# Attention of an eight-sequence tower: maxima from three product terms on row halves, side work in short pieces, GpSimd in another order

### Which function is being tuned?

```python
# tower of 8 layers of two convolutions, then:
q1, k1, q2, k2, v = heads(...)                    # 8 sequences of 512 tokens, 8 heads of 16 features
a1 = softmax(q1 @ k1.T / 4)                       # map 1, 512 x 512 for each head
a2 = softmax(q2 @ k2.T / 4)                       # map 2
o  = (a1 - lam * a2) @ v
h  = h + (groupnorm(o) * gn_w + gn_b) @ out_w.T + out_b
# then the router: top 6 of 64 experts for each token, at most 768 tokens to an expert,
# the experts' gated products, and shared experts; the result is added to h
```

### What does the change do?

The maxima are taken from scores of three of the six product terms (48 rows). The rows of map 2 are laid out anew, so that its three terms stand at rows 64 to 111, its other three at 16 to 63, and its two maxima at rows 0 and 1; rows 2 to 15 are zero. Outside the first group the units alternate between the maps, and two are issued together at each even unit. VectorE's side work is cut into pieces at more units. GpSimd scatters 10, 9 and 5 at a time, none of them before the fourth part is split; it does the first part of the next batch before it waits for the scatters.

```diff
+MAX_TERMS = 3
+MAXIMA_AT = (KT, 0)
+K_ROWS = (KM, 64 + MAX_TERMS * HD)
+def term_row(m, k):
+    return k * HD if m == 0 else (64 + k * HD if k < MAX_TERMS else (k - MAX_TERMS + 1) * HD)
...
-        M_BANK = [u % 3 for u in range(UNITS - 1)] + [1]
-        M_BACK = [4, 2, 4] + [3] * (UNITS - 4) + [2]
+        def scores_at(t, g, s):
+            return (s // 8, s % 8) if (t, g) == (0, 0) else (s % 2, s // 2)
...
-            sp.wait_ge(consts_ready, 2).then_inc(sp_passed, 1)
-            for p in range(2):
-                for j in (1, 3):
-                    sp.dma_start(stack[p][j][KT:KM]...  # rows of ones; now behind the loads of first()
...
+                sp.wait_ge(stack_cleared, 4).then_inc(sp_passed, 1)
                 load_stack(0, 2, 0)
...
                     if has(t, g, "M"):
-                        if g == 0 and u % 8 == 0:
-                            for j in (0, 1) if u == 0 else (2, 3):
-                                pe.wait_ge(loaded[j], 16 * TERMS * (t + 1))
-                        m = 4 * UNITS * t + UNITS * g + u
-                        if not (isinstance(m, int) and m < 3):
-                            pe.wait_ge(max_ready, m - M_BACK[u] + 1)
-                        mp_, h, q = u // 8, 2 * g + (u // 4) % 2, u % 4
-                        pe.matmul(ps_m[M_BANK[u]][:], stack[par][2 * mp_][0:KT, h, q * P:(q + 1) * P],
-                                  stack[par][2 * mp_ + 1][0:KT, h, :], start=True, stop=True
-                                  ).then_inc(mxmm_done, 1)
+                        if (t, g) == (0, 0):
...
+                            slots = (u,)
+                        else:
+                            if g == 0 and u == 0:
+                                for j in range(4):
+                                    pe.wait_ge(loaded[j], 16 * TERMS * (t + 1))
+                            slots = (u, u + 1) if u % 2 == 0 else ()
+                        if slots:
+                            m = 4 * UNITS * t + UNITS * g + slots[-1]
+                            if m >= 3:
+                                pe.wait_ge(max_ready, m - 2)
+                        for s in slots:
+                            m = 4 * UNITS * t + UNITS * g + s
+                            mp_, i = scores_at(t, g, s)
+                            h, q = 2 * g + i // 4, i % 4
+                            r = 64 * mp_
+                            pe.matmul(ps_m[m % 3][:], stack[par][2 * mp_][r:r + MAX_TERMS * HD, h, q * P:(q + 1) * P],
+                                      stack[par][2 * mp_ + 1][r:r + MAX_TERMS * HD, h, :], start=True, stop=True
+                                      ).then_inc(mxmm_done, 1)
...
-                        pe.matmul(ps_e[u % 2][:], stack[p][2 * m_ + 1][0:KM, h, c * P:(c + 1) * P],
-                                  stack[p][2 * m_][0:KM, h, :], start=True, stop=True).then_inc(smm_done, 1)
+                        pe.matmul(ps_e[u % 2][:], stack[p][2 * m_ + 1][0:K_ROWS[m_], h, c * P:(c + 1) * P],
+                                  stack[p][2 * m_][0:K_ROWS[m_], h, :], start=True, stop=True).then_inc(smm_done, 1)
...  ScalarE
-                        for j, when in enumerate(((1, 5), (1, 12), (2, 1), (2, 8))):
+                        for j, when in enumerate(((1, 5), (1, 12), (2, 3), (2, 9))):
                             if (g, u) == when:
                                 middle(b, j)
...
-                        if (g, u) == (3, 10):      # xn
+                        if (g, u) == (3, 12):
...
-                        if (g, u) == (0, 13):      # exponentials of the router
+                        if (g, u) == (1, 1):
...  GpSimd
                 if g == 1:
+                    if F:
+                        take_rest(t + 1, 0)
+                        low(t + 1, 0)
                     if earlier and routed_to_slots(t - 3):
                         pool.wait_ge(scattered, 16 * QT * TOPK * (t - 2)).then_inc(pool_passed, 1)
                         pool.memset(freed[:], 0.0).then_inc(rows_free, 1)
                     if F:
-                        take_rest(t + 1, 0)
-                        low(t + 1, 0)
                         take_rest(t + 1, 1)
                         low(t + 1, 1)
                         take_rest(t + 1, 2)
-                cuts = (0, 4, 10, 15, 19)
+                cuts = (0, 4, 10, 10, 19)
                 if g == 2:
                     if F:
                         low(t + 1, 2)
-                    if sent:
-                        scatter(t - 2, par, *cuts[0:2])
-                    if F:
                         take_rest(t + 1, 3)
                         low(t + 1, 3)
                     if sent:
-                        scatter(t - 2, par, *cuts[1:3])
+                        scatter(t - 2, par, cuts[0], cuts[2])
...  VectorE
             def first():
-                stats(0)
+                for part in range(3):
+                    stats(0, part)
+                for p in range(2):
+                    for j in (2, 3):
+                        dve.memset(stack[p][j][0:32], 0.0).then_inc(stack_cleared, 1)
...
-                    if u == 3 and has(t, g, "Mprev"):
-                        split_rows(mn)
-                    if u == 10 and has(t, g, "Xprev"):
+                    if u in (3, 4) and has(t, g, "Mprev"):
+                        split_rows(mn, u - 3)
+                    if u in (10, 11, 12) and has(t, g, "Xprev"):
...
```

More of the change, by code:

```diff
@@ L578, in attention @@
          shifted_ready, prob_exp, r_chain, mask_ready, rank_done, rows_out, slots_ready, scattered,
-         macc_ready, t_chain2, rows_free, mask_cleared, picks_kept) = [sem(n) for n in names]
+         macc_ready, t_chain2, rows_free, stack_cleared, mask_cleared, picks_kept) = [sem(n) for n in names]
         stored = [sem(f"stored{j}") for j in range(4)]
@@ L653, in first @@
                 keep_parts(0, 3)
+                sp.wait_ge(stack_cleared, 4).then_inc(sp_passed, 1)
                 load_stack(0, 2, 0)
                 load_stack(0, 3, 0)
+                sp.wait_ge(consts_ready, 2).then_inc(sp_passed, 1)
+                for p in range(2):
+                    for j in (1, 3):
+                        sp.dma_start(stack[p][j][MAXIMA_AT[j // 2]:MAXIMA_AT[j // 2] + 2].rearrange("a h (n c) -> a (h n) c", c=P),
+                                     ones[0:KM - KT, :].unsqueeze(1).to_broadcast([KM - KT, HEADS * QT, P])
+                                     ).then_inc(ones_rows, 16)
             def step(t, g, par):
@@ L1138, in _, with stats @@
             dve.memset(freed[:], 0.0).then_inc(rows_free, 2)
[L1140 to L1144, removed]
+            def stats(b, part):
+                if part == 0:
+                    dve.wait_ge(htok_ready, b + 1)
+                if part < 2:
+                    for q in (2 * part, 2 * part + 1):
+                        last = dve.bn_stats(fstats[:, q, :], htok[:, q, :])
+                    if part == 1:
+                        last.then_inc(f_stats, 1)
+                    return
                 dve.wait_ge(f_stats, b + 1).then_inc(dve_passed, 1)
@@ L1157, in first, with split_rows @@
             def first():
-                stats(0)
+                for part in range(3):
+                    stats(0, part)
+                for p in range(2):
+                    for j in (2, 3):
+                        dve.memset(stack[p][j][0:32], 0.0).then_inc(stack_cleared, 1)
                 for j in range(4):
                     take_rest(0, j)
-            def split_rows(n):
+            def split_rows(n, part):
+                src = psB[0:UNITS, 0:P]
+                if part == 1:
+                    dve.wait_ge(mp_chain, n + 1)
+                    dve.tensor_tensor(mp[:, 1, :], src, mp[:, 0, :], ALU.subtract).then_inc(rows_ready, 1)
+                    return
                 dve.wait_ge(nm_turned, n + 1)
@@ L1166, in split_rows, with output @@
                     dve.wait_ge(rows_stored, 16 * n)
-                src = psB[0:UNITS, 0:P]
                 dve.tensor_copy(mp[:, 0, :], src).then_inc(mp_chain, 1)
[L1169 to L1174, removed]
+            def output(n, gg, part):
                 o = psB[:].rearrange("p (q j c) -> p q j c", q=QT, j=4)
[L1176 to L1186, removed]
+                if part == 0:
+                    dve.wait_ge(o_turned, n + 1)
+                    dve.reciprocal(rsum[:], o[:, :, :, HD]).then_inc(o_chain, 1)
+                    dve.wait_ge(o_chain, 3 * n + 1)
+                    dve.tensor_tensor(rsum[:, :, 2:4], rsum[:, :, 2:4],
+                                      neglam[:, 2 * gg:2 * gg + 2].unsqueeze(1).to_broadcast([P, QT, 2]), ALU.mult
+                                      ).then_inc(o_chain, 1)
+                elif part == 1:
+                    dve.wait_ge(o_chain, 3 * n + 2)
+                    dve.tensor_tensor(on[:], o[:, :, :, 0:HD], rsum[:].unsqueeze(3).to_broadcast([P, QT, 4, HD]),
+                                      ALU.mult).then_inc(o_chain, 1)
```

(89 more changed lines are left out.)

28 lines of the change are left out of this document (13 added, 15 removed).

### Where does the old version spend its time?

How to read it: one execution, slowest core, us unless ns; L and a number is a source line. 1 busy time by engine, 2 the same in 40 slices (tenths; PEclk the granted TensorE clock), 3 DMA queues, 4 the chain that set the end, 5 groups by cost and what they waited for, 6 DMA issues and landing times. The chain is left out here.

```text
span 1478.5 us, 26463 instructions
## 1 busy us (share of the span) xinstructions
PE 1325.4 (90%) x8628; PEld 818.5 (55%) x8628; DVE 1007.7 (68%) x2231; ACT 695.0 (47%) x1330; POOL 536.1 (36%) x607
## 2 busy tenths in 40 slices
PE   6999999999984799888898989788399999999994
PEld 5999999999981223333333333222256555544442
DVE  6566666666651778988797888694267775577775
ACT  3433443344332367777686767567144444222221
POOL 2211121112103412466767676544100000377774
PEclk9999999999995799999999999899599999999997
DMA  7960000000005354361716254300278888567898
GB/s 213 407 243 1 0 0 0 0 0 0 0 2 108 68 83 89 54 138 46 142 38 125 67 90 92 62 10 6 72 280 283 283 283 279 171 189 189 185 174 93
DMA packets 99821, 168.82 MB, mean 114 GB/s; under 512 B 20143, under 2 KB 61494, under 8 KB 96534
## 3 DMA queue, kind: packets, MB, share of 16 engines
q1 hardware_dynamic: 90518, 152.18, 36.5%
q0 software_dynamic: 9216, 15.58, 7.0%
HBM read 95.97 MB, written 74.97 MB: 116 GB/s over the span
## 5 line engine op out<-in xcount | busy, mean ns | idle before, releaser
L1197 DVE TENSOR_REDUCE nm<-ps_m 128x1 f32<-128x512 f32 x512 | 328.4, 682 | 83.3 <-PE ps_m L754 80.6
L937 ACT ACTIVATE ex<-ps_e 128x512 f32<-128x512 f32 x512 | 288.3, 597 | 121.4 <-PE ps_e L769 119.1
L754 PE MATMUL ps_m<-stack 96*128 96x512 bf16 x512 | 200.9, 397 | 48.1 <-DVE nm L1197 29.5
L1779 POOL DMA_INDIRECT got<-expert_out,idx x144 | 142.6, 990 | 260.5 <-DMA expert_out<-yt 216.9
L769 PE MATMUL ps_e<-stack 98*128 98x512 bf16 x512 | 197.3, 387 | 13.5 <-ACT ex L937 10.8
L209 PE MATMUL y<-conv_w,X 128*128 (+1 forms) x1536 | 183.1, 276 | 0.0
L209 PE MATMUL y<-conv_w,hidden 128*128 (+1 forms) x1536 | 182.0, 275 | 0.0
L209 PEld LDWEIGHTS y<-conv_w,X 128*128 128x128 f32 x1536 | 177.9, 193 | 0.0
L161 POOL TENSOR_TENSOR X<-X,gb 128x512 f32<-128x512 f32 x64 | 66.4, 1038 | 306.0 <-PE y L209 306.0
L209 PEld LDWEIGHTS y<-conv_w,hidden 128*128 128x128 f32 x1536 | 176.6, 192 | 0.0
L1064 POOL DMA_INDIRECT dispatched<-R,sidx x144 | 142.2, 987 | 62.1 <-issue 52.0
(11 more groups left out here) (208 smaller groups left out, 1966.7 us busy)
## 6 DMA issues: line engine op xcount, KB each, us to landing
dispatched<-zrow SPq DMA_DIRECT2D x48, 512.0 KB, 5.8
stack<-parts_scratch SPq DMA_DIRECT2D x192, 128.0 KB, 6.1
rows<-dispatched SPq DMA_DIRECT2D x32, 768.0 KB, 5.2
expert_out<-yt SPq DMA_DIRECT2D x32, 768.0 KB, 3.8
gates_spread<-dense_gates SPq DMA_DIRECT2D x128, 128.0 KB, 3.6
parts_scratch<-parts SPq DMA_DIRECT2D x32, 384.0 KB, 2.8
wgu<-in_experts_gu SPq DMA_DIRECT2D x64, 128.0 KB, 2.0
wdn<-in_experts_down SPq DMA_DIRECT2D x64, 64.0 KB, 1.8
```

Of the source, the lines that this page charges most:

```text
L754: pe.matmul(ps_m[M_BANK[u]][:], stack[par][2 * mp_][0:KT, h, q * P:(q + 1) * P], stack[par][2 * mp_ + 1][0:KT, h, :], start=True, stop=Tru ...
L937: act.activation(ex[:, 4 * (c % 2) + u % 4, :], ps_e[u % 2][:], ACT.Exp, scale=float(HD) ** -0.5).then_inc(exp_done, 1)
L1197: dve.tensor_reduce(nm[:, g % 2, u:u + 1], ps_m[M_BANK[u]][:], AX.X, ALU.max, negate=True).then_inc(max_ready, 1)
L1779: pool.indirect_dma_start(got[m % NG][:, k, :], None, dram["rows_y"], bass.IndirectOffsetOnAxis(ap=idx[:, m, k:k + 1], axis=0)).then_inc(g ...
```

### What were the times without the change?

| | us |
|---|---|
| median of 3 runs (1477.49 to 1482.46) | 1479.0 |
| the profiled execution | 1480.27 |
| its span in the trace | 1478.5 |

### What was expected?

It took TensorE's in-order holds to make VectorE wait, with GpSimd's loop limiting the gain: 1479 - 8 (six scattering batches) - 10 (two batches before) + 3 (start) = 1464 us, range 1441 to 1484.

### Did it help?

Change in run time: +3.1%.

| | us |
|---|---|
| after, median of 4 runs (1520.77 to 1523.21) | 1521.96 |
| before, median over the runs of the same series | 1478.78 |
| ratio, 95% interval | 1.0306 [1.0273, 1.0338] |
| the profiled execution of after, its span | 1522.44, 1519.7 |

A forecast was written before the change was run, and what follows sets the result against it.

The forecast's parts named there:

- A pair saves 0.22 us: Attention, TensorE: two maps' score matmuls side by side on separate row halves save 0.22 us, 7 us over a batch's 64 units.
- The start: 10 us of gain in the first two batches less 3 us of cost: Two batches before the scattering ones gain 5 us each; four clears and later rows of ones cost about 3 us.
- Shorter pieces cut into VectorE's waits: Attention, VectorE: shorter pieces cut into the same waits for scores as the pairs, about 7.7 us per batch.
- GpSimd's loop of 66.8 us: Scattering batches: 48.1 us from fourth low to next rest plus 18.7 to the next fourth low; 68.1 us before.
- the way to the other side: Late rest at GpSimd stalls ScalarE and through it TensorE; a scattering batch takes 70.5 us, the kernel 1486 us.
- the gain to 1.3 us a batch: GpSimd with all 24 scatters in one stretch limits each of six scattering batches to 1.3 us saved, not 5; 8 us.
- it idled 5.4 us in a batch: Kernel before, GpSimd: 5.4 us idle in the 46.1 us from fourth low half to next first rest, 40.7 of work.

The follow-up runs named there:

- load wait shortened: Against the changed kernel, the first group of every batch runs map 1's eight units first, then map 2's; 1492.21 us, ratio to before 1.0088.

### Why was the prediction wrong?

It gave 1464 us, with 1484 us as the upper end, and a 0.7 chance of a faster kernel; 1522 us were measured. The main cause is that TensorE, at the start of every batch, waits for loads of map 2's queries and keys that it used to need 8 us later. The steps in turn:

- **When map 2's parts are needed: left out, and the main cause.** The prediction priced TensorE, VectorE and GpSimd and no load. Before, a batch began with eight units of map 1, and the parts of map 2, which SyncE's queue loads last, had these units to land. As pairs take one unit of each map, TensorE now waits for all four operands at the batch's first unit: 7.5 to 10 us each time, 53.6 us in six waits in 400 us of trace, with ScalarE and VectorE idle beside it, and the granted clock between 600 and 1000 us at 0.92 where it had been 0.97. With map 1's eight units first and map 2's behind them in the first group of every batch, and nothing else altered, waits of at most 3.2 us were left of these (7.6 us in five) and the kernel took 1492.2 instead of 1522.0 us: 29.8 of the 43 us. With the loads issued ahead of the exchange of the maxima instead it took 1492.9 us, and 24.8 us of those waits stayed.
- **"A pair saves 0.22 us": wrong in size, about nothing was saved.** The pair does run on both halves at once: it holds TensorE for 0.33 us where two units on the same rows took 0.54. But beside 48-row matmuls the 98- and 112-row ones lose the hidden weight load, 0.10 us, on the way in and on the way out. A pair and two transposed scores took 0.88 us before (4 x 0.22) and take 0.78 to 0.88 us now. The Trainium skill, TensorE: Matmul & The Clock Gate, Part 3, The mechanism, says that a weight load is pulled ahead of matmuls in flight where its row group doesn't conflict with theirs, or where it goes to the background weight buffer. By the first case the two halves overlap; the traces agree, with 0.33 us for the pair, whose two loads start together. Matmuls of 96 and 98 rows, which share rows, followed at 0.22 us in the kernel before with their 0.10 us loads hidden, as the second case would have it; behind a pair of 48 rows there are 0.23 us in which no load is under way, and no run here shows why the load isn't pulled ahead there. With both maps on the same rows a pair took 0.54 us, but the scattering batches, at the full clock, took 67.8 us where they took 68.0 with row halves; the whole kernel was slower by 11 us, in terms of the kernel before, with intervals that overlap. So a gain of the row halves in the kernel's time is not shown.
- **The start: 10 us of gain in the first two batches less 3 us of cost, neither seen.** With the load wait shortened, the first output of a batch on VectorE came at 597.8 us, where it had come at 596.7 us before the change. Nothing was gained there, and no run takes the clears and the later rows of ones by themselves.
- **"Shorter pieces cut into VectorE's waits": not borne out.** Where the load wait was shortened and half of the scatters were left out, the changed kernel's median batch was 64.0 us and the old one's 64.1 us. Pieces and cheaper maxima together moved nothing there, unless the 1.7 us a batch that TensorE still waited for loads (8.5 us in five waits) hid a gain of that size. What sets these 64 us was not tried.
- **GpSimd's loop of 66.8 us: its work was right, the conclusion in part.** From the fourth low part through 24 scatters to the next batch's first rest (the remainder from which ScalarE takes the middle part) 48.1 us were predicted; with the load wait shortened the trace has 47.9 (780.12 to 827.98), without a gap longer than 0.44 us. The stretch from there to the next fourth low part was to shrink to 18.7 us and took 20.2, as the late rest stalls ScalarE by 2.4 us and TensorE by 2.2, after which the clock is down for about 3 us. (It was down as long in the kernel before, behind a wait of 1.8 us in each batch: a matmul of 512 columns took 0.61 us at 805.40.) That is the way to the other side which the prediction named, a late rest that stalls ScalarE and TensorE, with a batch of 68.0 us and not 70.5. In the kernel as changed it didn't show, as GpSimd itself waited for the stalled engines, 44.4 us in five waits between 600 and 1000 us.
- **GpSimd's new order was taken to hold the gain to 1.3 us a batch: against the old order it was an advantage.** With the old order of GpSimd put back alone the changed kernel took 1530.0 us, 8 us more; with the loads issued earlier as well, 1502.7 against 1492.9 us.
- **The kernel before was taken as not held by GpSimd, since it idled 5.4 us in a batch.** With half of its scatters left out it took 1461.7 us, 0.984 of the whole kernel beside it, its batch fell from 68.1 to 64.1 us, and ScalarE's wait for GpSimd's rest (12.9 us in nine waits between 600 and 1000 us) was gone. An engine that waits a little in every round can still set the round's length, if its waits lie where others wait for it.

Left open in part: some 14 us that the kernel with the load wait shortened is slower than before. Its profiled execution was the fastest of eight, with a span of 1484.6 against 1478.5 us. What it shows is the clock and one stall. In the second scattering batch (71.5 against 68.2 us) the granted clock was 0.50 from 671 to 686 us with TensorE busy all the time, right behind a wait of 1.8 us at unit 8 for the loads. In the last scattering batch (72.9 against 69.1 us) GpSimd stood still for 8.9 us between two scatters, and TensorE waited 7.8 us for the normalized rows that GpSimd makes behind them. The stall itself is not new, as the kernel before had it too, but there TensorE waited 3.6 us for it:

```profile
947.35 0.98 POOL L1082 DMA_INDIRECT dispatched<-R,sidx  x1 [8.89 <-issue]
```

```profile
944.15 0.99 POOL L1064 DMA_INDIRECT dispatched<-R,sidx  x1 [10.19 <-issue]
```

The first is from the kernel with the load wait shortened, the second from the kernel before; the profile names no cause for either, and with half of the scatters left out neither kernel has the stall. The other runs differ in the clock: of the eight, the three with spans of 1484.6 to 1485.4 us had a mean granted clock of 0.938 to 0.942 and the five of 1489.5 to 1495.3 us one of 0.931 to 0.934, while the kernel before had 0.949 to 0.957. That fits a clock that stays low longer behind a wait, but no run separates it from the other causes.

### What carries over to other kernels?

When the order of units is changed, list for each operand when it is first needed and when its load lands, before pricing any engine: an interleaving that pairs the two halves of a batch also takes away the head start that the second half's loads had.
Price a smaller matmul by the spacing of the sequence that it will stand in, with its neighbours of another height. Here the weight load that they had hidden from each other came back.
To learn whether an engine bounds a loop, take half of its work away and time it; its idle time doesn't tell. Here GpSimd had the least busy time of the four engines, 252 of 400 us, and still held the loop.
Compare two variants by their batches and their clock as well as by their medians: here one execution took 88.8 us for a single batch with 40 us of it at the lower clock, while its steady batches took 67.8 us.

### What did the runs show of the hardware?

- Two 48-row matmuls on rows 0 to 47 and 64 to 111, 512 columns each, into two banks, held TensorE for 0.33 us together; two on the same rows held it for 0.54 us.
- A matmul of 98 rows ahead of one of 48 held TensorE for 0.32 us and ahead of one of 96 for 0.22 us, at the full clock. The weight load, 0.10 us, started 0.22 us ahead of its own matmul in the second case and with it in the first.
- After 9 us of idle TensorE (granted clock 0.50 from 829 to 841 us) its 512-column matmuls showed 0.61 us instead of 0.39, at the lower clock; after an idle time of 2.2 us, with a short burst behind it, they did so too, and the rows from 834 us on were back at 0.39. In one execution the granted clock stayed at 0.50 from 975 to 1015 us with TensorE busy in all of these 40 us.
